# Spline-loop operands in PSUM and idle TensorE products between the passes of a four-layer graph network

## The diff under test

The masks (`pick_bits`), a turn's part of the basis (`turn_basis`, copied at the start of each turn) and the messages of the spline loop get places in PSUM banks 5, 6 and 7 instead of SBUF. Separately, TensorE runs products of a tensor of ones into PSUM bank 2 (bank 5 before the last pass) at fixed places of its program; nobody reads their results.

```diff
-        pick_bits = sb("pick_bits", [NP, SLOTS, LS, PICKS], I32)
...
+        turn_basis = ps[0:NP, 7, 0:CORNERS * L].rearrange("p (t k) -> p t k", k=CORNERS)
+        pick_bits = ps[0:NP, 5, 0:L * PICKS].bitcast(I32).rearrange("p (s t k) -> p s t k", s=SLOTS, k=PICKS)
+
+        def messages(c):
+
+            bank, at = (6, c * LS * D) if c < 3 else (7, CORNERS * L + (c - 3) * LS * D)
+            return ps[0:NP, bank, at:at + LS * D].rearrange("p (t f) -> p t f", f=D)
...
+                ones16 = ones[:, :].bitcast(BF16)
+
+                def idle_products(count, bank=2):
+
+                    for _ in range(count):
+                        pe.matmul(ps[:, bank, 0:2 * P], ones16[:, 0:P], ones16[:, 0:2 * P], start=True, stop=True)
...
                 all_copied()
+                idle_products(150)
                 mend("cheb0")
+                idle_products(300)
                 mend("cheb1")
+                idle_products(34)
...
+                    idle_products(4)
+                idle_products(75)
                 mend("gatv2")

+                idle_products(42)
                 place = {step_: group.n + i + 1 for i, step_ in enumerate(SPLINE_ORDER)}
...
                     ins.then_inc(group_in_psum, 1)
                     group.up()
+                    idle_products(2)
                 all_copied()
+                idle_products(130)
                 sum_into_sources()
+                idle_products(130, 5)
                 mend("agnn")
...
-                        nc.scalar.activation(parts[:, c, :, 0:D], prod[:, c * LS:(c + 1) * LS, :], ACT.Copy)\
+                        nc.scalar.activation(parts[:, c, :, 0:D], messages(c), ACT.Copy)\
...
+                vec.wait_ge(group_copied, 6 * len(GROUPS) + len(SPLINE_ORDER))
...
-                    vec.tensor_scalar(pick_bits[:, :, :, :].rearrange("p s t k -> p (s t) k"),
+                    vec.tensor_scalar(turn_basis, basis[:, bass.ds(t0, L), :], 1.0, None, ALU.mult)
+                    vec.tensor_scalar(pick_bits.rearrange("p s t k -> p (s t) k"),
...
-                        msg = prod[:, c * LS:(c + 1) * LS, :]
+                        msg = messages(c)
...
-                        vec.tensor_tensor(slot, slot, over(basis[:, bass.ds(t0 + c * LS, LS), :], D), ALU.mult)\
+                        vec.tensor_tensor(slot, slot, over(turn_basis[:, c * LS:(c + 1) * LS, :], D), ALU.mult)\
```

## What the kernel has to compute

```python
x = _layernorm(x + _L0_gnn_ref(...))          # pass "gat", then gates
x = _layernorm(x + _L1_gnn_ref(...))          # passes "cheb0", "cheb1", "gatv2"
x = _layernorm(x + _L2_gnn_ref(x, edge_attr_2, L2_gnn_weight, edge_index))   # spline loop
x = _layernorm(x + _L3_gnn_ref(...))          # pass "agnn"

def _L2_gnn_ref(x, edge_attr, weight, edge_index):
    bu = _tent_basis(edge_attr[:, 0], k1)
    bv = _tent_basis(edge_attr[:, 1], k2)
    basis = (bu[:, :, None] * bv[:, None, :]).reshape(-1, k1 * k2)
    xj = x[edge_index[1]]
    w2 = weight.reshape(k1 * k2, f_in, f_out)
    msg = basis[:, 0:1] * (xj @ w2[0])
    for k in range(1, k1 * k2):
        msg = msg + basis[:, k:k + 1] * (xj @ w2[k])
    return jax.ops.segment_sum(msg, edge_index[0], num_segments=n_nodes)
```

## Baseline

| what | value |
|---|---|
| time, median of 3 runs | 2456.57 us (2452.24 to 2459.41) |
| the profiled execution's own time | 2474.99 us |
| its span in the profile | 2473.3 us |
| TensorE matmul busy | 1919.3 us (78%) |
| VectorE busy | 1784.1 us (72%) |
| GpSimd busy | 1706.5 us (69%) |
| ScalarE busy | 923.5 us (37%) |
| chain that ended last, largest lines | TensorE L787 32%, GpSimd gathers of the spline loop L669 19% |

### Its profile

How to read it: one execution, slowest core, us unless ns; L and a number is a source line. 1 busy time by engine, 2 the same in 40 slices (tenths; PEclk the granted TensorE clock), 3 DMA queues, 4 the chain that set the end, 5 groups by cost and what they waited for, 6 DMA issues and landing times.

```text
span 2473.3 us, 51102 instructions
## 1 busy us (share of the span) xinstructions
PE 1919.3 (78%) x20474; PEld 1696.9 (69%) x20474; DVE 1784.1 (72%) x4218; ACT 923.5 (37%) x1017; POOL 1706.5 (69%) x1620
## 2 busy tenths in 40 slices
PE   2788886369994899967899945887888876789990
PEld 2788786369993899957889923554555543789990
DVE  7699999365653456535999877877878787588776
ACT  1477877334453255523455541000000000345553
POOL 6777774457775677755677745777777774667774
PEclk7888988589997899968999967999999998899995
DMA  6234432212221222204212232111111111422220
GB/s 225 83 118 135 132 119 94 74 45 76 75 61 46 61 68 68 68 24 173 68 55 67 56 118 100 51 48 47 49 47 49 49 48 29 174 68 61 68 58 21
DMA packets 84657, 189.99 MB, mean 77 GB/s; under 512 B 32016, under 2 KB 50776, under 8 KB 80706
## 3 DMA queue, kind: packets, MB, share of 16 engines
q1 hardware_dynamic: 32802, 134.36, 14.9%
q0 software_dynamic: 51744, 54.17, 10.1%
HBM read 108.02 MB, written 80.41 MB: 76 GB/s over the span
## 4 chain that ended last, share of the span: by engine, by line
PE 33%; POOL 26%; DVE 19%; issue 12%; ACT 6%; DMA 3%; ACTq 0%; POOLq 0%; DVEq 0%; SPq 0%
PE ps L787 32%; POOL edges_d L669 19%; POOL agg L669 4%; POOL rows L669 3%; DVE edges_d L1498 3%; DVE rows L1273 3%; DVE edges_d L1572 2%; DVE bigT L1572 2%; ACT scan L1082 1%; DVE bigT L1643 1%; POOL starts_dram L672 1%; DMA starts_dram<-scan 1%; DVE edges_d L1643 1%; DVE smallT L1246 1%; DVE agg L1246 1%
## 5 line engine op out<-in xcount | busy, mean ns | idle before, releaser
L669 POOL DMA_INDIRECT edges_d<-tab_y_dram,attr x425 | 447.7, 1053 | 155.6 <-issue 129.2
L787 PE MATMUL ps<-nodes,edges_d 125*128 125x160 bf16 x7140 | 498.9, 234 | 60.3 <-DVE nodes L1540 39.0
L787 PEld LDWEIGHTS ps<-nodes,edges_d 125*128 125x128 bf16 x7140 | 498.6, 98 | 60.9 <-DVE nodes L1540 39.4
L669 POOL DMA_INDIRECT rows<-tab_cheb_dram,src_i x374 | 382.3, 1022 | 148.5 <-issue 113.0
L787 PE MATMUL ps<-nodes,aggn 125*128 125x180 bf16 (+2 forms) x3546 | 388.7, 242 | 93.5 <-issue 39.7
L857 PE MATMUL ps<-edges_d,scan 125*125 125x480 bf16 x1700 | 375.9, 380 | 109.2 <-DVE edges_d L2068 109.2
L857 PEld LDWEIGHTS ps<-edges_d,scan 125*125 125x125 bf16 x1700 | 234.5, 141 | 250.6 <-DVE edges_d L2068 113.7
L787 PE MATMUL ps<-nodes,agg 125*128 125x180 bf16 (+2 forms) x3564 | 334.0, 242 | 56.9 <-DVE rows L1273 56.8
L787 PEld LDWEIGHTS ps<-nodes,aggn 125*128 125x128 bf16 x3546 | 287.2, 100 | 98.5 <-issue 59.6
L787 PEld LDWEIGHTS ps<-nodes,agg 125*128 125x128 bf16 x3564 | 281.8, 100 | 61.8 <-DVE rows L1273 49.9
L669 POOL DMA_INDIRECT rows<-tab_dram,src_i x209 | 242.7, 1161 | 69.2 <-issue 62.2
(11 more groups left out here) (382 smaller groups left out, 3107.3 us busy)
## 6 DMA issues: line engine op xcount, KB each, us to landing
src<-srcT_dram SPq DMA_DIRECT2D x70, 437.5 KB
scan_dram<-scan SPq DMA_DIRECT2D x17, 1700.0 KB
scan_dram<-scan SPq DMA_DIRECT2D x34, 425.0 KB
scanD_dram<-scan SPq DMA_DIRECT2D x34, 400.0 KB
tab_y_dram<-edges_d SPq DMA_DIRECT2D x5, 1920.0 KB, 6.0
starts_dram<-scan SPq DMA_DIRECT2D x2, 3400.0 KB, 13.8
edges_d<-tab_y_dram,attr POOLq DMA_INDIRECT x425, 2.5
src<-srcT_dram SPq DMA_DIRECT2D x18, 375.0 KB
```

The source lines that it names most:

```text
L669: pool.indirect_dma_start(o, None, table, bass.IndirectOffsetOnAxis(index, 0)).then_inc(s, SLOT)
L787: ins = pe.matmul(column_ps(name, i), hots_[b][lot][:, i * NP:i * NP + P], parts_[:, part, at:at + PICKS * w], start=(lot == 0 and part == 0),
```

## Forecast, written ahead of the run

It took the pool engine's gathers to bound the spline loop and TensorE's clock to slow the passes: 2456.6 - 28 (PSUM operands) - 7 (idle products) = 2421 us, range 2396 to 2446.

## On the chip

The edit saved 0.60% of the run time.

| what | before | after |
|---|---|---|
| time, median of 10 runs each | 2458.34 us (2452.24 to 2463.13) | 2442.95 us (2440.13 to 2448.29) |
| span of the profiled execution | 2473.3 us | 2441.4 us |
| GpSimd busy | 1706.5 us | 1676.2 us |
| TensorE matmul busy | 1919.3 us | 1992.7 us |

The ratio of the times is 0.9940, 95% interval 0.9929 to 0.9951: the kernel became faster by some 15 us, where 35 were forecast. The two spans differ by 31.9 us, twice as much as the times. That disagreement is the first thing to explain.

A forecast was written before the change was run, and what follows sets the result against it.

The forecast's parts named there:

- That the gathers set the loop: Spline loop: the pool engine's 415 gathers, mean 1055 ns, set its end, with every gap before one put to issue.
- That an operand in PSUM frees the gathers: Spline loop: vector operations reading one side from PSUM disturb gathers less, so most of about 48 us delay goes.
- That 48 us of delay were there, of which 28 go,: Spline loop: (1055 - 940) ns times 415 gathers is about 48 us of delay; 28 go, additions and one-hots stay.
- That the multiply by the basis was the example to go by,: Spline loop: a gather beginning beside this all-SBUF multiply took 1.60 us, against 0.94 us undisturbed.
- That the idle products give 7 us: TensorE before recurrences, attention pass and dense steps: 150 (20 us) or 300 (36 us) products fit their gaps, saving 7 us.
- The way to a slower time: Half clock makes 150 and 300 idle products overrun by 13 and 29 us, PSUM relieves nothing: about 2495 us; slower 0.05.
- The copy of the basis: Spline loop, vector engine: the added copy costs a fraction of a microsecond a turn and lies off the path.

## Looking back

### Why the prediction was right in its direction and twice too large

The kernel became faster because VectorE's masked copy, and in fewer cases its multiply by the basis, no longer hold up GpSimd's gathers, which set the spline loop: of 31.4 us of delay 17.4 were left, and the masked copy's 11.8 us went to nothing. With the PSUM places alone the kernel took 2445.80 us against 2459.29, a ratio of 0.9943, as good as the whole change's 0.9940. With the idle products alone, at the counts of the change, it took 2459.40 us: they gave nothing.

**That the gathers set the loop** held. They waited for nothing but their issue before and after, and the loop went with their durations: from the first gather's start to the last one's end 561.3 us in the second profile of the kernel before, 547.5 us after.

**That an operand in PSUM frees the gathers** held, and the runs make it sharper. Most late gathers started while VectorE already ran an operation with both inputs in SBUF and had more than 0.12 us of it to go: one that started with 0.27 us of the masked copy to go took 1.08 instead of 0.94 us, while in the second profile 81 that started with 0.06 to 0.14 us of a splitting operation to go took 0.94 to 0.96 us. With the masks in PSUM, 83 gathers start under the masked copy and none is late; with only the turn's basis in PSUM, 83 start under the multiply, 0.60 us or more before its end, and none is late.
**That 48 us of delay were there, of which 28 go,** is the first step that failed: the term was sized from one profiled execution that the timed runs do not look like. The profiled execution of the kernel before took 2474.99 us, 15.6 us more than the slowest of its three timed runs (2459.41 us), and the table of the profile showed both. In a second profile of the same kernel, with a span of 2460.0 us, the loop took 561.3 us instead of 576.9, and the delays summed to 31.4 us instead of 46.9. The change took 14.0 us of that, down to 17.4. Against the first execution the forecast of 28 was close (its loop was 29.4 us longer than that after), but 28 was a choice and no sum: of the two additions and five one-hots that were to keep 20 us, the first addition alone kept 17.4. Why the first execution was longer is not settled. None of the 45 timed runs of the kernel before, with the result and on one chip after it, took over 2463.5 us; on a second chip seven runs took 2464.68 to 2474.42 us, so the first execution may have come from such a chip.

**That the multiply by the basis was the example to go by,** from one gather of 1.60 us, failed with it. It delayed a gather by some 0.6 us, but only when it started 0.04 us or more ahead of it. That was so for 22 gathers in the first profile (13.8 us) and for 3 in the second (1.8 us). What cost more in the second was the masked copy, 11.8 us (12.6 in the first), and the first addition, 16.9 us (12.3), which the change leaves in SBUF.

**That the idle products give 7 us** is the second step that failed: measured, they gave 0. Each pass was taken to start at full clock if its train of idle products merely ended inside the gap. The 150 products took 16.55 us, not the estimated 20, since they ran at a granted clock of 1.00 and not in part at the half clock that the estimate allowed for; they left 4.00 us idle, and the recurrence's first 19.7 us ran at 0.91, as against 0.90 before. With 184, 350 and 105 products in place of 150, 300 and 75, again without the PSUM places, 0.28 us were left before the first recurrence, that stretch ran at 1.00, the recurrences took 256.2 and 256.1 us instead of 258.8 and 257.5, and the kernel took 2452.84 us instead of 2459.40. So a gain of the forecast size, 6.6 us, was there to be had, 1.4 to 2.6 us a pass, and the trains of the change end too early for it. The Trainium skill says, on "TensorE: Matmul & The Clock Gate", section "What's actually happening", that the throttled clock is the default and activity releases it; the traces agree: 0.91 in the first 19.7 us behind 4.00 us of idling, 1.00 behind 0.28 us.

**The way to a slower time**, trains that overrun their gaps at half clock, did not occur: they ran at 110 ns a product (16.55 us for 150). Its own terms, 2456.6 and overruns of 13 and 29 us, add up to 2499 us and not to 2495. The copy of the basis, put off the path at a fraction of a microsecond a turn, took 0.27 us.

### What to carry to other kernels

Set the profiled execution's own time beside the timed runs before a delay is summed over its rows; where it lies outside them, a count of collisions in it need not be the usual count, and a second profile on the chip of the timed runs shows how far it varies. Where GpSimd's gathers set the time, list which VectorE operations with both inputs in SBUF are running as a gather starts: moving one input of the long ones to PSUM took away that delay here, and the rest of the pattern shifted with it. Idle products that are to keep TensorE's clock up have to reach to the first real product; trains that left 4 to 6 us bought nothing here.

### What the runs showed that was not expected

- The order of two starts decides over 0.6 us. In the first profile of the kernel before all multiplies that started at most 0.03 us ahead of a gather, or behind it, left it at 0.94 us, and all that started 0.05 us or more ahead made it take 1.46 to 1.60 us; at 0.04 us both occurred. In both profiles most multiplies lie within 0.2 us of that edge, which is how one program can have two lengths of its loop.
- The delay of a gather was the rest of the running two-input operation less about 0.12 us: 0.27 us left gave 0.14, 0.33 gave 0.21, 0.74 gave 0.61 (means of the second profile by operation).
- The kernel before took 2459.29 us on one chip and 2468.97 us on another. With 1896.4 to 1898.7 us outside the loop in every trace without idle products, on both chips, the difference lies by estimate in the loop; that it is the same pattern at another frequency is likely and was not traced there.
- A one-hot at a gather's start can go with a delay too. In the kernel after, 84 gathers started under one, all with only 0.12 to 0.13 us of it to go, and none was late. In the first profile of the kernel before, 23 started with some 0.20 us of it to go and were 0.31 us late, each with a two-input splitting operation (L2066) that started behind the gather. Whether the one-hot held them or the splitting operation is not shown.

```profile
1683.79 0.38 DVE L2042 TENSOR_SCALAR scan<-nodes,codes 125x625 bf16<-125x625 f16 x1
1683.97 1.25 POOL L669 DMA_INDIRECT edges_d<-tab_y_dram,attr  x1 [0.30 <-issue]
1684.08 0.32 DVE L2066 TENSOR_TENSOR agg<-prod,agg 125x160 bf16<-125x160 f32 x1
```
